# Token tower: swiglu output products behind all six gate and up blocks, six product buffers, late gelu work in other places

## The chip, the cores and the metric

One core of one Trainium2 chip runs the whole program. The metric is the device time of one execution in microseconds (us), as the median of several runs. Lower is better.

## The reference

4 x 1024 token ids go through three stages; each adds its result to the residual `h` (256 wide).

```python
h = tok(x)                             # 16 bits of an id -> three sine layers (64 wide) -> 256
h = h + attn(layernorm(h))             # the block below
h = h + ffn(layernorm(h))              # w1 to 1024, quantised piecewise-linear gelu, w2 back to 256

def attn(x):
    xn = rmsnorm(x)
    a  = 0.001 + 0.998 * sigmoid(xn Wd + bd)
    x  = x + scan(h_t = a_t * h_{t-1} + sigmoid(xn Wg + bg) * tanh(xn Wv + bv))
    xn = rmsnorm(x)
    return x + (silu(xn W_gate) * (xn W_up)) W_out      # 256 -> 768 -> 256: "the swiglu"
```

## The kernel before

The 4096 tokens are eight chunks of 512. Each engine has its own program; semaphores tie them together, and the order on each engine is written out by hand. The bodies of the loop are software-pipelined: body `i` does the front of chunk `i` (embedding, the scan's products, the scan), the swiglu and the first feed-forward product of chunk `i-1`, and the rest of the gelu and the second feed-forward product of chunk `i-2`. There are ten bodies; the third to the eighth have all three parts (those that this text calls full bodies).

A body opens, on TensorE, with the swiglu of chunk `i-1` in six blocks `f` = 0 to 5. `gate_up` (L498) makes two products of six matmuls each: gate into PSUM bank `2f % 4`, up into bank `(2f+1) % 4`. Four banks serve this, so block `f` takes the banks of block `f-2`. Per block the other engines do this:

- ScalarE (L743): `th = tanh(gate/2)`, from PSUM.
- VectorE (L965), called **sg** here: `th = (th+1) * gate`; its semaphore `sg_rdy` frees the gate bank.
- VectorE (L970), called **sw**: `sw[f % RA] = th * up`; its semaphore `sw_rdy` frees the up bank.
- TensorE `swiglu_out` (L505, matmuls on L511): adds `sw` times a block of `W_out` into two row banks. It reads a buffer of `sw`, of which there are `RA` = 3.

So the gate product of block `f` waits for sg of block `f-2`, and the up product for sw of block `f-2`.

Between these VectorE does other work. The gelu of a chunk has four quarters `q`. ScalarE makes `segments` and `grid_values` (two gelu tables at 128 x 1024, L685 and L686); VectorE makes `slopes` (L886, L888, L891) and `values` (L897, L900), and `interpolate` is one and then the other. The second feed-forward product (`down`) waits for all four quarters. Quarter 0 and slopes(1) are done in the body before; the table `LATE` says behind which block's sw the rest of chunk `i-2` stands, and `GRID` does so for ScalarE. `grid_values(3)` takes a buffer that values(1) frees. `first_stats` (L921, L926) gives the layernorm statistics of chunk `i`; GpSimd makes scales from them and then `x` (L389, four instructions), and TensorE spreads the scales over the partitions (`spread_scales`, L475), for VectorE's `scaled_sines` (L944) and its low part (L949). Behind all six output products VectorE adds the residual (L986), takes its statistics, and normalises (`third_norm`, L955); TensorE transposes that (`to_columns`, L488) behind the first two quarters of `down` (L522).

Of the kernel before, what the change touches and what calls it, by code (L numbers as in the profile page):

```python
# [38 lines left out]
STEP = ROUND / QUANT  # L39
SEG = 64  # L40
LN_EPS, RMS_EPS = 1e-5, 1e-6
RA = 3
RG = 2
RM = 3
WARM = (7, 2, 2, 2, 4)
# [1 line left out]

LATE = ((1, 1),), (), ((2, 0),), ((2, 1),), ((3, 0),), ()  # L50
GRID = ((2, 0), (2, 1)), ((3, 0),), ((3, 1),), (), (), (), ()


def tower(nc, ids, ids_rows, w_sine, w_emb, impulse, vectors, w_gvd, w_gu, w_out, f_w1, f_w2, f_b2,
# [4 lines left out]
    FS = w_out.shape[0] // P  # L59
    FF = f_w2.shape[0] // P  # L60
    FP = FF // 2
# [5 lines left out]
    with ExitStack() as ctx:  # L67
# [121 lines left out]
        s_whi = sem("weights_hi")  # L189
# [105 lines left out]
        def active(first, looped_offset):  # L295
            return 0 <= first - looped_offset < NCH
# [125 lines left out]
        def _(pe):  # L422
# [119 lines left out]
            def body(i, first, pair_):  # L542
                if active(first, 0):
                    if first == 0:
                        pe.wait_ge(loads["small"], NSMALL)
                        pe.wait_ge(s_const, 8)
                        fold_transpose()
                    wait(pe, h3_rdy, i - 1, 2, behind=1)
                    if first == 1:
                        pe.wait_ge(s_const, 9)  # L550
                    embed(i, first)
                    if first == 0:
                        fold_weights()
                if active(first, 1):
                    c = i - 1
                    wait(pe, t3_hi, c, KD)
                    wait(pe, t3_lo, c, KD)
                    if first == 1:
                        pe.wait_ge(s_whi, 2)
                        pe.wait_ge(s_wlo_v, 2 * KD)  # L560
                    for f in range(FS):
                        gate_up(i, first, f)
                        if f == 2:
                            if first == 1:
                                pe.wait_ge(s_whi, 3)
                            if active(first, 0):
                                wait(pe, h_rdy, i, 1)
                            else:
                                wait(pe, h3_rdy, c - 1, 2)
                        if f == FS - 1 and active(first, 0):  # L570
                            spread_scales(i)
                        if f >= 2:
                            swiglu_out(c, f - 2)
                if first == 0:
                    keep_warm(trb[1], WARM[1], sines3[:, 0])
                    spread_scales(i)
                if active(first, 1):
                    swiglu_out(i - 1, FS - 2)
                    swiglu_out(i - 1, FS - 1)
                if active(first, 0):  # L580
                    if first == 0:
                        pe.wait_ge(s_whi, 1)
                        pe.wait_ge(s_wlo_v, KD)
                    wait(pe, xs_hi, i, 1)
                    wait(pe, xs_lo, i, 1)
                    for n in range(NG):
                        use = GVD0 + n
                        bank_free(pe, i, first, use)
                        col = (n % 3 * KD + n // 3) * P
                        folded_product(mmb[use % 4][:], slice(col, col + P)).then_inc(gvd_mm[0], 1)  # L590
                if first == NCH + 1:
                    last_down(i)
                elif active(first, 2):
                    wait(pe, ffn_rdy, i - 2, FP)
                    down(i, first, 0)
                    down(i, first, 1)
                    if first == NCH:
                        down(i, first, 2)
                if first == 1:
                    wait(pe, h3_rdy, i - 1, 2)  # L600
                    keep_warm(rowb[1], WARM[2], sines3[:, 0])
                if active(first, 1):
                    wait(pe, xn3_rdy, i - 1, 1)
                    to_columns(xn, t4_mm)
                if first == NCH:
                    down(i, first, 3)
                elif active(first, 2) and first < NCH:
                    down(i, first, 2)
                if first == 1:
                    keep_warm(rowb[1], WARM[3], sines3[:, 0])  # L610
                if active(first, 1):
                    wait(pe, t4_hi, i - 1, KD)
                    wait(pe, t4_lo, i - 1, KD)
                    if first == 1:
                        pe.wait_ge(s_wlo_v, 2 * KD + 1)
                        pe.wait_ge(s_wlo_p, 1)
                if active(first, 0):
                    wait(pe, scan_rdy, i, KD)
                    for half in range(2):
                        for t in (2 * half, 2 * half + 1):  # L620
                            for k in range(KD):
                                mm = pe.transpose(trb[half][:, (t % 2 * KD + k) * P:(t % 2 * KD + k + 1) * P],  # L622
                                                  gate_t[:, k, t * P:(t + 1) * P], ident[:])
                        mm.then_inc(t2_mm[0], 1)
                if first == 0:
                    keep_warm(rowb[1], WARM[4], sines3[:, 0])
                for b in range(FF):
                    if active(first, 1):
                        use = FF10 + b
                        bank_free(pe, i, first, use)  # L630
                        product(mmb[use % 4][:], wf1, slice(b * P, (b + 1) * P), xtb).then_inc(f1_mm[0], 1)
                    if b == 1 and active(first, 2) and first < NCH:
                        down(i, first, 3)
                    if b == FF - 2 and active(first, 0):
                        wait(pe, xn2_rdy, i, 1)
                        to_columns(xn, t3_mm)

            iterations(pe, body)


# [164 lines left out]
        def _(dve):  # L805
# [97 lines left out]
            def interpolate(c, q):  # L903
                slopes(c, q)
                values(c, q)
# [23 lines left out]
            def body(i, first, pair_):  # L929
# [29 lines left out]
                if active(first, 1):  # L959
                    c = i - 1  # L960
                    for f in range(FS):
                        gate, up = mmb[(GU0 + 2 * f) % 4][:], mmb[(GU0 + 2 * f + 1) % 4][:]

                        wait(dve, th_rdy, c, f + 1)
                        V.scalar_tensor_tensor(out=th[:, f % 2], in0=th[:, f % 2], scalar=1.0, in1=gate, op0=ALU.add,  # L965
                                               op1=ALU.mult).then_inc(sg_rdy[0], 1)
                        wait(dve, gu_mm, c, 2 * f + 2)
                        wait(dve, sg_rdy, c, f + 1)
                        wait(dve, out_mm, c, f - RA + 1)
                        V.tensor_tensor(sw[:, f % RA], th[:, f % 2], up, ALU.mult).then_inc(sw_rdy[0], 1)  # L970
                        if f == 1 and active(first, 0):
                            first_stats()
                        if active(first, 2):
                            for q, step in LATE[f]:
                                (slopes, values)[step](i - 2, q)
                    if active(first, 0):
                        scaled_sines()
                    if active(first, 0):
                        scaled_sines_lo()
                    if active(first, 2):  # L980
                        values(i - 2, FP - 1)
                    wait(dve, stored, c, 0)
                    for half in range(2):
                        wait(dve, hx_rdy, c, 1)
                        wait(dve, out_mm, c, FS)
                        V.tensor_tensor(h3[:, 1 - parity, 2 * half:2 * half + 2].rearrange("p t d -> p (t d)"), rowb[half][:],  # L986
                                        x2[:, 2 * half:2 * half + 2].rearrange("p t d -> p (t d)"),
                                        ALU.add).then_inc(h3_rdy[0], 1)
                    wait(dve, h3_rdy, c, 2)
                    stats(lambda t: h3[:, 1 - parity, t], st3, mv3, c, st3_rdy, mv3_rdy)  # L990
                else:
                    if active(first, 0):
                        first_stats()
                        folded_lo()
                        scaled_sines()
                        scaled_sines_lo()
                        split_lo(1, st_gu, wgu, 0)
# [102 lines left out]
```

## Time and profile before

| what | value |
|---|---|
| median of three runs | 518.72 us (517.27 to 518.93) |
| the profiled execution | 517.49 us, span from first to last instruction 515.7 us |
| TensorE busy | 482.7 us, 94% of the span |
| VectorE busy | 397.2 us, 77% |
| ScalarE busy | 278.3 us, 54% |
| GpSimd busy | 120.9 us, 23% |

The engine names in the rows are PE (TensorE), PEld (its weight loads), DVE (VectorE), ACT (ScalarE), POOL (GpSimd), SP (SyncE). A matmul's row gives a modelled end, so successive matmuls overlap in the rows; their rate is read from one start to the next. "L495" is line 495 of the kernel before.

### The profile page before, as it was taken

The page shows a single profiled execution, that of the slowest core. Times are in us where ns is not written, and L with a number is a line of the kernel's source. Part 1 is how long each engine was busy: PE and PEld are TensorE (multiplying, and loading weights), DVE is VectorE, ACT ScalarE, POOL GpSimd, SP SyncE. Part 2 cuts the span into 40 slices and gives each one's busy share as a digit, 9 for nine tenths or more (in the row PEclk, how much of TensorE's full clock was granted, in tenths as well). Part 3 has the DMA queues.
Part 4 walks back from the last instruction along what each step waited for, and adds up shares of the span by engine and source line. Part 5 has one row for each costly group of instructions (what it writes and reads, how often), then busy time and mean ns, then how long its engine had stood idle before and what let it go on. Part 6 is the DMA issues. An engine that isn't in the chain of part 4 may idle for free.

```text
span 515.7 us, 6982 instructions
## 1 busy us (share of the span) xinstructions
PE 482.7 (94%) x2356; PEld 396.1 (77%) x2356; DVE 397.2 (77%) x647; ACT 278.3 (54%) x436; POOL 120.9 (23%) x150
## 2 busy tenths in 40 slices
PE   7867999889999999999999999999999999999954
PEld 4325678568898888888897889888988888789844
DVE  5845664668996899689977998789968996896595
ACT  4876412498147933685348714891478335930580
POOL 1041630221522062205121332205220621000000
PEclk8875999999999999999999999999999999999996
DMA  8600000000001000100001000100010001000101
GB/s 250 210 1 1 0 0 1 0 2 1 0 2 42 0 2 0 42 1 0 0 0 41 0 0 0 41 0 0 0 41 0 0 0 37 4 1 2 41 0 41
DMA packets 7855, 10.34 MB, mean 20 GB/s; under 512 B 733, under 2 KB 6942, under 8 KB 7838
## 3 DMA queue, kind: packets, MB, share of 16 engines
q1 hardware_dynamic: 7838, 10.12, 6.0%
q8 instruction: 9, 0.15, 0.1%
q14 instruction: 8, 0.07, 0.0%
HBM read 5.93 MB, written 4.19 MB: 20 GB/s over the span
## 4 chain that ended last, share of the span: by engine, by line
PE 77%; DVE 13%; ACT 6%; issue 1%; DMA 1%; POOL 0%; POOLq 0%; SPq 0%; DVEq 0%; ACTq 0%
PE bank L495 37%; PE bank L511 16%; PE bank L522 9%; PE bank L482 6%; PE bank L488 3%; PE bank L622 2%; PE bank L447 2%; DVE wf_lo L874 1%; DVE arena L891 1%; DVE arena L897 1%; DVE arena L888 1%; DVE arena L916 1%; DVE bank L910 1%; DVE arena L831 1%; PE bank L467 1%
## 5 line engine op out<-in xcount | busy, mean ns | idle before, releaser
L511 PE MATMUL bank<-wout,sw 128*128 128x256 f32 x384 | 88.1, 379 | 0.0
L495 PE MATMUL bank<-xt_a_hi,wgu_hi 128*128 128x512 f32 x192 | 81.3, 423 | 4.2 <-DVE xt_a_lo L880 1.8
L511 PEld LDWEIGHTS bank<-wout,sw 128*128 128x128 f32 x384 | 72.2, 190 | 10.3
L495 PE MATMUL bank<-xt_a_hi,wgu_lo 128*128 128x512 f32 x192 | 75.6, 394 | 0.0
L495 PE MATMUL bank<-xt_a_lo,wgu_hi 128*128 128x512 f32 x192 | 75.5, 393 | 0.0
L743 ACT ACTIVATE arena<-bank 128x512 f32<-128x512 f32 x48 | 28.4, 593 | 79.3 <-PE bank L495 78.9
L888 DVE TENSOR_TENSOR arena<-arena 128x1024 f32<-128x1024 f32 x32 | 44.0, 1374 | 22.3 <-ACT arena L686 22.3
L785 ACT ACTIVATE arena<-bank,vecs 128x512 int16<-128x512 f32 x64 | 42.6, 679 | 33.0 <-PE bank L495 33.0
L522 PE MATMUL bank<-wf_hi,ffn 128*128 128x256 f32 x224 | 54.5, 283 | 0.0
L522 PE MATMUL bank<-wf_lo,ffn 128*128 128x256 f32 x224 | 53.6, 279 | 0.0
L495 PE MATMUL bank<-xt_b_hi,wf_hi 128*128 128x512 f32 x128 | 52.5, 410 | 0.7
L495 PE MATMUL bank<-xt_b_hi,wf_lo 128*128 128x512 f32 x128 | 50.6, 395 | 0.0
L495 PE MATMUL bank<-xt_b_lo,wf_hi 128*128 128x512 f32 x128 | 50.6, 395 | 0.0
L770 ACT ACTIVATE arena<-bank,vecs 128x512 f32<-128x512 f32 x48 | 32.7, 688 | 26.3 <-PE bank L482 26.3
L495 PEld LDWEIGHTS bank<-xt_a_hi,wgu_hi 128*128 128x128 f32 x192 | 36.5, 190 | 13.0 <-issue 3.9
L495 PEld LDWEIGHTS bank<-xt_a_lo,wgu_hi 128*128 128x128 f32 x192 | 36.5, 190 | 7.9
L522 PEld LDWEIGHTS bank<-wf_lo,ffn 128*128 128x128 f32 x224 | 42.1, 188 | 0.5
L522 PEld LDWEIGHTS bank<-wf_hi,ffn 128*128 128x128 f32 x224 | 42.0, 188 | 0.5
L495 PEld LDWEIGHTS bank<-xt_a_hi,wgu_lo 128*128 128x128 f32 x192 | 36.4, 190 | 7.2
L965 DVE SCALAR_TENSOR_TENSOR arena<-arena,bank 128x512 f32<-128x512 f32 x48 | 32.5, 676 | 11.9 <-ACT arena L743 11.9
L891 DVE TENSOR_TENSOR arena<-arena 128x1024 f32<-128x1024 f32 x32 | 39.3, 1229 | 1.1
L897 DVE SCALAR_TENSOR_TENSOR arena<-arena 128x1024 f32<-128x1024 f32 x32 | 39.0, 1220 | 0.4
(118 smaller groups left out, 905.9 us busy)
## 6 DMA issues: line engine op xcount, KB each, us to landing
out<-arena SPq DMA_DIRECT2D x7, 512.0 KB, 2.9
arena<-f_w SPq DMA_DIRECT2D x2, 1024.0 KB, 13.0
arena<-w_gu SPq DMA_DIRECT2D x1, 1536.0 KB, 8.4
arena<-w_gvd SPq DMA_DIRECT2D x1, 768.0 KB, 5.0
arena<-w_out SPq DMA_DIRECT2D x1, 768.0 KB, 10.1
out<-arena SPq DMA_DIRECT2D x2, 256.0 KB, 2.1
arena<-ids SPq DMA_DIRECT2D x2, 128.0 KB, 3.6
arena<-w_sine SPq DMA_DIRECT2D x1, 192.0 KB, 3.8
```

Source lines behind the costliest of these rows:

```text
L482: mm = pe.matmul(dst, lhs, rhs, start=n == 0, stop=n == len(terms) - 1)
L488: mm = pe.transpose(trb[k][:, t * P:(t + 1) * P], src[:, t, k * P:(k + 1) * P], ident[:])
L495: mm = pe.matmul(dst, lhs, rhs, start=n == 0, stop=n == len(terms) - 1)
L511: mm = pe.matmul(dst, sw[:, a, rows_], wout[0][:, f, :], start=f == 0 and t % 2 == 0, stop=f == FS - 1 and t % 2 == 1, skip_group_check=True)
L522: mm = pe.matmul(mmb[use % 4][:, t % 2 * D:(t % 2 + 1) * D], ffn[:, b, t * P:(t + 1) * P], wf2[e][:, b, :], start=b == 0 and e == 0, stop= ...
L743: nc.scalar.activation(th[:, f % 2], mmb[(GU0 + 2 * f) % 4][:], ACT.Tanh, scale=0.5).then_inc(th_rdy[0], 1)
L770: nc.scalar.activation(gvd[:, g, k], mmb[(GVD0 + n) % 4][:], ACT.Tanh, bias=gvd_b[:, g, k:k + 1], scale=1.0 if g == 1 else 0.5).then_inc(g ...
L785: nc.scalar.activation(num[:, b], src, ACT.Identity, bias=f1_b[:, b:b + 1]).then_inc(num_rdy[0], 1)
L888: V.tensor_tensor(g[:, 1], g[:, 1], g[:, 0], ALU.subtract).then_inc(diff_rdy[0], 1)
L891: V.tensor_tensor(g[:, 1], g[:, 1], num2[:, q], ALU.mult).then_inc(prod_rdy[0], 1)
L897: V.scalar_tensor_tensor(out=g[:, 0], in0=g[:, 1], scalar=1.0 / SEG, in1=g[:, 0], op0=ALU.mult, op1=ALU.add).then_inc(interp_rdy[0], 1)
L965: V.scalar_tensor_tensor(out=th[:, f % 2], in0=th[:, f % 2], scalar=1.0, in1=gate, op0=ALU.add, op1=ALU.mult).then_inc(sg_rdy[0], 1)
```

## The change

Four things change. TensorE makes all twelve gate and up products first; the scale spread and the six output products follow in one run. `sw` gets six buffers. On VectorE the first statistics stand behind block 2 and not behind block 1; the late gelu work stands elsewhere: values(1) behind block 1 (was block 0), slopes(2) behind block 5 (was 2), values(2) between the scaled sines and their low part (was behind block 3), slopes(3) behind the low part (was block 4).

```diff
-RA = 3
+RA = 6
-LATE = ((1, 1),), (), ((2, 0),), ((2, 1),), ((3, 0),), ()
+LATE = (), ((1, 1),), (), (), (), ((2, 0),)
...
                     for f in range(FS):
                         gate_up(i, first, f)
-                        if f == 2:
...
-                        if f == FS - 1 and active(first, 0):
-                            spread_scales(i)
-                        if f >= 2:
-                            swiglu_out(c, f - 2)
+                    if active(first, 0):
+                        spread_scales(i)
+                        wait(pe, h_rdy, i, 1)
+                    else:
+                        wait(pe, h3_rdy, c - 1, 2)
+                    if first == 1:
+                        pe.wait_ge(s_whi, 3)
+                    for f in range(FS - 2):
+                        swiglu_out(c, f)
...
-                        if f == 1 and active(first, 0):
+                        if f == 2 and active(first, 0):
                             first_stats()
...
                     if active(first, 0):
                         scaled_sines()
+                    if active(first, 2):
+                        values(i - 2, FP - 2)
                     if active(first, 0):
                         scaled_sines_lo()
                     if active(first, 2):
-                        values(i - 2, FP - 1)
+                        interpolate(i - 2, FP - 1)
```

On TensorE, in a full body of the loop, the end of block 2's up product and what follows it; before:

```order
L495 MATMUL bank<-xt_a_lo,wgu_hi 128x512
L511 MATMUL bank<-wout,sw 128x256 [waits sw_rdy,h_rdy]
L511 MATMUL bank<-wout,sw 128x256 x3
L240 REGISTER_ALU
L495 MATMUL bank<-xt_a_hi,wgu_hi 128x512 [waits sg_rdy]
```

In the changed kernel, at the same place:

```order
L495 MATMUL bank<-xt_a_lo,wgu_hi 128x512
L240 REGISTER_ALU
L495 MATMUL bank<-xt_a_hi,wgu_hi 128x512 [waits sg_rdy]
L495 MATMUL bank<-xt_a_hi,wgu_lo 128x512
L495 MATMUL bank<-xt_a_lo,wgu_hi 128x512
```

The output product that stood ahead of the gate product of block 3, which waits for `sg_rdy`, is gone from there; the same holds for blocks 4 and 5.

On VectorE, in the same body, from sg of block 1 to sg of block 2 and the work behind that block; before:

```order
L965 SCALAR_TENSOR_TENSOR arena<-arena,bank 128x512 [waits th_rdy]
L240 REGISTER_ALU
L240 REGISTER_ALU [waits sg_rdy,gu_mm]
L970 TENSOR_TENSOR sw<-arena,bank 128x512 [waits out_mm]
...
L921 BN_STATS st<-arena 128x6 [waits h_rdy]
...
L926 BN_AGGR mv<-st 128x2 [waits st_rdy]
...
L965 SCALAR_TENSOR_TENSOR arena<-arena,bank 128x512 [waits th_rdy]
L240 REGISTER_ALU
L970 TENSOR_TENSOR sw<-arena,bank 128x512 [waits out_mm,sg_rdy,gu_mm]
...
L886 TENSOR_SCALAR arena<-arena 128x1024 [waits seg_rdy]
```

In the changed kernel, where VectorE's lines from L886 to L970 are two lower:

```order
L963 SCALAR_TENSOR_TENSOR arena<-arena,bank 128x512 [waits th_rdy]
...
L968 TENSOR_TENSOR sw<-arena,bank 128x512 [waits out_mm]
...
L895 SCALAR_TENSOR_TENSOR arena<-arena 128x1024 [waits prod_rdy]
L898 TENSOR_SCALAR ffn<-arena 128x1024 [waits interp_rdy]
...
L963 SCALAR_TENSOR_TENSOR arena<-arena,bank 128x512 [waits th_rdy]
L240 REGISTER_ALU
L240 REGISTER_ALU [waits sg_rdy,gu_mm]
L968 TENSOR_TENSOR sw<-arena,bank 128x512 [waits out_mm]
...
L919 BN_STATS st<-arena 128x6 [waits h_rdy]
```

values(1) has come between block 1 and block 2, the statistics have gone behind block 2, and block 2's sw has its register instruction between two sets of waits, as only blocks 0 and 1 had before.

On VectorE, from sw of block 5 to the residual add; before, with one part of the gelu in it:

```order
L970 TENSOR_TENSOR sw<-arena,bank 128x512 [waits out_mm,sg_rdy,gu_mm]
L240 ISA [waits xs_hi,bc_mm]
L944 TENSOR_TENSOR arena<-bank,arena 65x512 [waits t3_mm]
L949 TENSOR_TENSOR xs_lo<-arena,xs_hi 65x512 [waits xs_hi]
L897 SCALAR_TENSOR_TENSOR arena<-arena 128x1024 [waits prod_rdy]
L900 TENSOR_SCALAR ffn<-arena 128x1024 [waits interp_rdy]
L240 REGISTER_ALU
L986 TENSOR_TENSOR arena<-bank,arena 128x512 [waits out_mm,hx_rdy,stored]
```

In the changed kernel, with four parts:

```order
L968 TENSOR_TENSOR sw<-arena,bank 128x512 [waits out_mm,sg_rdy,gu_mm]
...
L884 TENSOR_SCALAR arena<-arena 128x1024 [waits seg_rdy]
L886 TENSOR_TENSOR arena<-arena 128x1024 [waits grid_rdy]
L889 TENSOR_TENSOR arena<-arena 128x1024 [waits frac_rdy,diff_rdy]
...
L942 TENSOR_TENSOR arena<-bank,arena 65x512 [waits t3_mm]
L895 SCALAR_TENSOR_TENSOR arena<-arena 128x1024 [waits prod_rdy]
L898 TENSOR_SCALAR ffn<-arena 128x1024 [waits interp_rdy]
L947 TENSOR_TENSOR xs_lo<-arena,xs_hi 65x512 [waits xs_hi]
...
L884 TENSOR_SCALAR arena<-arena 128x1024 [waits seg_rdy]
...
L986 TENSOR_TENSOR arena<-bank,arena 128x512 [waits out_mm,hx_rdy,stored]
```

slopes(2), values(2) and slopes(3) have moved here, ahead of the residual add (the rows left out at the end are the rest of slopes(3) and values(3)).

## Rows read from the trace of the kernel before

**Rows 1.** The page: granted clock in 40 slices; costliest L495 group (busy, mean ns, idle before).

```profile
PEclk8875999999999999999999999999999999999996
...
L495 PE MATMUL bank<-xt_a_hi,wgu_hi 128*128 128x512 f32 x192 | 81.3, 423 | 4.2 <-DVE xt_a_lo L880 1.8
```

**Rows 2.** Chain that ended last, 226 to 282: start us, us, what.

```profile
226.33 8.19 PE bank L495 x36
...
236.25 2.73 PE bank L495 x12
...
270.59 0.70 DVE arena L916
```

**Rows 3.** Stretches: length, busy us (count) of PE, PEld, DVE, ACT, POOL, then granted clock.

```profile
225.98:280.85 54.87, 54.75 (x288) 46.99 (x287) 45.87 (x75) 31.30 (x51) 14.91 (x17) 1.00 0.03 10
...
114.70:118.40 3.70, 3.70 (x9) 2.92 (x10) 2.68 (x3) 1.78 (x4) 0.00 (x0) 0.54 0.02 4
```

**Rows 4.** Timeline of TensorE: start, duration, instruction, [idle before <-releaser].

```profile
114.70 0.59 PE L495 MATMUL bank<-xt_a_hi,wgu_hi 128*128 128x512 f32 x1 [1.75 <-DVE xt_a_lo L880]
...
234.36 1.89 PE L511 MATMUL bank<-wout,sw 128*128 128x256 f32 x8
...
271.33 0.50 PE L495 MATMUL bank<-xt_b_hi,wf_hi 128*128 128x512 f32 x1
271.67 0.40 PE L495 MATMUL bank<-xt_b_hi,wf_lo 128*128 128x512 f32 x1
```

**Rows 5.** Timeline of ScalarE in the same body: tanh(1), grid_values(3), tanh(3).

```profile
233.06 0.57 ACT L743 ACTIVATE arena<-bank 128x512 f32<-128x512 f32 x1
...
235.82 1.06 ACT L685 ACTIVATE arena<-arena 128x1024 f32<-128x1024 int16 x1
...
237.84 0.57 ACT L743 ACTIVATE arena<-bank 128x512 f32<-128x512 f32 x1
```

**Rows 6.** Timeline of VectorE in the same body, from sg of block 1 on.

```profile
233.66 0.69 DVE L965 SCALAR_TENSOR_TENSOR arena<-arena,bank 128x512 f32<-128x512 f32 x1 [0.49 <-ACT arena L743]
234.54 0.69 DVE L970 TENSOR_TENSOR sw<-arena,bank 128x512 f32<-128x512 f32 x1 [0.19 <-PE bank L495]
235.14 1.40 DVE L921 BATCH_NORM_STATS2 st<-arena 128x6 f32<-128x256 f32 x4
...
236.94 0.65 DVE L965 SCALAR_TENSOR_TENSOR arena<-arena,bank 128x512 f32<-128x512 f32 x1
...
238.29 0.42 DVE L886 TENSOR_SCALAR arena<-arena 128x1024 int16<-128x1024 int16 x1
...
241.05 0.68 DVE L965 SCALAR_TENSOR_TENSOR arena<-arena,bank 128x512 f32<-128x512 f32 x1
...
243.67 0.94 DVE L900 TENSOR_SCALAR ffn<-arena 128x1024 fp32r<-128x1024 f32 x1
...
252.12 1.22 DVE L897 SCALAR_TENSOR_TENSOR arena<-arena 128x1024 f32<-128x1024 f32 x1
253.37 0.69 DVE L900 TENSOR_SCALAR ffn<-arena 128x1024 fp32r<-128x1024 f32 x1
253.98 1.28 DVE L986 TENSOR_TENSOR arena<-bank,arena 128x512 f32<-128x512 f32 x2
...
259.45 1.63 DVE L955 TENSOR_SCALAR arena<-arena,mv,rstd 128x256 f32<-128x256 f32 x4
```

**Rows 7.** Timeline of GpSimd: first in body 1 (no gelu work beside it), then as above.

```profile
69.63 0.20 POOL L367 TENSOR_SCALAR pin<-mv 128x4 f32<-128x4 f32 x1 [6.89 <-DVE mv L926]
...
73.01 2.16 POOL L389 TENSOR_SCALAR arena<-arena,nmean,scales 128x256 f32<-128x256 f32 x4 [0.21 <-POOL scales L381]
...
242.54 3.56 POOL L389 TENSOR_SCALAR arena<-arena,nmean,scales 128x256 f32<-128x256 f32 x4 [0.28 <-POOL scales L381]
...
272.41 2.52 POOL L410 TENSOR_TENSOR arena<-arena 128x1024 f32<-128x1024 f32 x1 [2.12 <-DVE arena L1040]
```

**Rows 8.** Timeline of VectorE, slopes(1) at the end of the body.

```profile
273.96 2.05 DVE L888 TENSOR_TENSOR arena<-arena 128x1024 f32<-128x1024 f32 x1 [1.30 <-ACT arena L686]
```

More of the change, by code:

```diff
@@ L562, in body @@
                         gate_up(i, first, f)
-                        if f == 2:
[L564 to L569, printed above, removed]
-                        if f == FS - 1 and active(first, 0):
-                            spread_scales(i)
-                        if f >= 2:
-                            swiglu_out(c, f - 2)
+                    if active(first, 0):
[7 more added lines that the diff above has]
+                        swiglu_out(c, f)
                 if first == 0:
```

## The prediction

> **What bounds the kernel now.** First the page. TensorE's granted clock is nine tenths or more from the fifth slice to the last but one [rows 1], and the stretches show a full body as 54.87 us long with TensorE busy for 54.75 of them at clock 1.00 [rows 3]. The other full bodies of the loop are alike. So TensorE's order bounds the kernel, and a body gets shorter only where TensorE waits in it. I looked for such waits in the chain that ended last. In a body it is TensorE alone but for one place, where VectorE's L916 lets a feed-forward product go [rows 2]; that place lies far behind the swiglu, and the change leaves it alone.
>
> Two more things are read off for later. A block is 2.73 us of TensorE, and the three blocks that already stand without an output product between them take 8.19 = 3 x 2.73 [rows 2]. And a handover from VectorE to TensorE costs 0.15: L916 ends at 270.59 + 0.70 = 271.29 [rows 2], the second matmul behind it stands at 271.67 [rows 4], one step of 2.73 / 12 = 0.23 earlier is 271.44.
>
> **What the change takes away from the path: nothing.** Its matmuls are the same in number. What an output product did between blocks 2 and 5 was to give VectorE 1.7 us more per block. The question is therefore whether VectorE can free the banks at 2.73 us per block. I work it out in the body that begins at 225.98; times are those of its rows.
>
> **Block 3.** TensorE is free for it at 234.36, where the first output product stood [rows 4]. It waits for sg(1), which VectorE could begin at 233.66 only [rows 6], because ScalarE gave tanh(1) late (233.06, [rows 5]); the change moves nothing ahead of that. sg(1) ends at 234.35, plus 0.15: block 3 starts at 234.50. Wait 0.14.
>
> **Block 4** waits for sg(2). sw(1) is at 234.54 and the next instruction 0.60 later [rows 6]. There values(1) now stands: from 252.12 to 253.98 it takes 1.86 [rows 6]. sg(2) starts at 237.00 and ends at 237.68; block 4 can start at 237.83. TensorE would be there at 234.50 + 2.73 = 237.23. Wait 0.60.
>
> **Block 5** waits for sg(3). From sg to sw it is 0.88 where a register instruction stands between the waits, as in block 1 [rows 6], and by the order block 2's sw now has one. So sw(2) is at 237.88, the statistics begin at 238.48 and take 1.80 (235.14 to 236.94, [rows 6]): sg(3) from 240.28 to 240.96, block 5 at 241.11. TensorE would be there at 240.56. Wait 0.55. ScalarE is not what holds it: grid_values(3) must wait for values(1) until about 237.1, and its two tables take 2.02 to the next tanh (235.82 to 237.84, [rows 5]), so tanh(3) is through by 239.7.
>
> Together TensorE waits 0.14 + 0.60 + 0.55 = 1.29 us in a body. Queued behind these gate products are the scale spread and all six output products, so the end of the swiglu is as much later. The six buffers themselves cost nothing: the wait for `out_mm` was never the last to end, and sw now runs ahead of the output products.
>
> **Then the tail on VectorE.** The last sw follows block 5's start by half a block, a handover, a tanh and the step from sg to sw: 1.37 + 0.15 + 0.57 + 0.88 = 2.97 [rows 2, 5, 6], at 244.08; the next instruction at 244.68. Ahead of the residual add now stand twice slopes (2.76 each, 238.29 to 241.05), twice values (1.86 each), and L944 and L949 (0.60 each, taken as a sw step) [rows 6]: 10.44 in all, so the add begins at 255.12 where it began at 253.98. That is 1.14 later, less than TensorE's 1.29, and would be hidden.
>
> But GpSimd reads and writes beside it. Its four L389 start 3.38 behind L367 when VectorE does no gelu work beside them, and take 2.16 (73.01 - 69.63, [rows 7]); before they fell into values(2) and took 3.56 [rows 7]. The statistics are now through at about 240.4, L367 0.15 later, so the four lie from about 243.9 to 246.1, and slopes(2) from 244.68 on runs into three of them. What such a meeting costs VectorE: L900 took 0.94 beside L389 and 0.69 without it [rows 6], 0.25 each; a longer neighbour, L410 with 2.52 us, cost L888 0.83 (2.05, [rows 8], against the 1.22 of the like L897, [rows 6, 7]). I take three times 0.25 = 0.75. From below it is 0; from above the whole 2.16.
>
> The Trainium skill, page "SBUF — State Buffer", section "SBUF: two separate sides", speaks against the change here: a VectorE instruction with two SBUF inputs and a GpSimd instruction that reads SBUF take turns at one shared port pair, which the first holds to its end. The stretched rows agree that they get in each other's way. By that rule taken strictly each of three meetings costs the whole 0.54 of an L389, 1.62 a body, and the kernel would take some 534 us.
>
> With 0.75 the add begins 1.14 + 0.75 = 1.89 later. From the add to the end of L955 VectorE is busy throughout, and L955 ends at 259.45 + 1.63 = 261.08 [rows 6]; TensorE's transposes L488 started one handover behind it, just as the two quarters of `down` ahead of them were through, so neither side has slack. They now start 1.89 later: TensorE's 1.29, and 0.60 that it waits there. Behind this both are late by the same, and no later wait changes.
>
> **The other bodies.** Five full bodies are like this: 5 x 1.89 = 9.5. The one at 114.70 runs its first nine matmuls at half clock [rows 3, 4], so TensorE comes later to block 3 than VectorE does: I put 0.8 for blocks 4 and 5 and 0.5 for the transposes, an estimate from the same steps. The second body has no late gelu work and the ninth neither statistics nor GpSimd's L389; VectorE then has room in both, and I put nothing. If that cover is gone, each costs at most a full body's 1.9.
>
> Sum: 9.5 + 1.3 = 10.8. The profiled execution took 517.5, which gives 528.3. The four times that I have (three runs and this one) lie from 517.3 to 518.9, on average 518.1; so **528.9 us**.
>
> **Rivals.**
> - *The waits for sg alone* (the L389 miss slopes(2), or cost it nothing): 5 x 1.29 + 0.8 = 7.3, 525.4 us. For it: L389's place is worked out with an uncertainty of some tenths, and in a merged row. Against it: L900's 0.94. Chance 0.2.
> - *Faster, by fewer changes of kind.* The first matmul of a triple has 423 ns in the mean [rows 1], where its neighbours have 0.40 [rows 4]. Were that time which TensorE loses when it goes from fp32 output products back to blocks, the 0.02 over 192 instructions, some 4 us, bound the gain: 514. Against it: 8.19 = 3 x 2.73, so blocks cost the same with and without an output product ahead. It decides only if the waits stay under 0.7 a body. Chance 0.05.
> - *No change*: sg(1) comes earlier than in the trace, because ScalarE is through with the embedding and grid_values(2) sooner, and the chain of sg(1) to sg(3) then fits. It would need 1.3 us there; nothing that the change moves stands ahead of tanh(1). 518 us, chance 0.07.
> - *The clock falls.* At 114.70 TensorE had been idle for 1.75 us [rows 4], and the stretch behind it shows clock 0.54 over nine matmuls [rows 3], each some 0.2 longer: 1.8 us. In six bodies that is 11 on top, 540 us. Against it: the new waits are a third of that idle time each, and the body at 225.98, which has its wait for L916, shows 1.00. The Trainium skill, page "TensorE: Matmul & The Clock Gate", section "A second HAM failure mode: psum-queue depth-cycling", tells of a kernel in which frequent short idles between groups of matmuls made the clock swing. Chance 0.04.
>
> **How the numbers follow.** My forecast has 0.64. A measurement of this kernel can tell about 0.3%, 1.6 us, from no change. Faster takes 0.05, same 0.07, slower the rest, 0.88. The range reaches down past the first rival to 523.5; upwards to 532.5, where each meeting with L389 costs about twice what I took in some bodies; outside lie the faster and the unchanged case and the clock, and a little of the forecast on either side.
>
> **What the profile after should show.** Each full body of the loop 56.8 long in place of 54.87, clock 1.00. TensorE idle ahead of the gate products of blocks 4 and 5, about half a microsecond each, released by VectorE's sg, and little or nothing ahead of block 3. VectorE without a pause from sg(1) to sg(3). Beside L389, instructions of slopes(2) stretched by some 0.25 each, 0.75 in sum. TensorE idle by 0.6 ahead of the transposes behind `third_norm`. The second and the ninth body as long as before. The prediction is wrong if sg(3) starts less than 6 us behind sg(1), if slopes(2) is not stretched, or if the residual add is not late against TensorE.

## The result and the profile after

The kernel after takes 527.51 us (median of four runs, 525.69 to 528.14), the kernel before 518.61 us (517.27 to 518.93): a ratio of 1.0177 [1.015, 1.0204], slower by 8.9 us. The profiled execution took 525.69 us, its span is 523.7 us in place of 515.7. The ratios, here and below, are taken over the fast executions, so they are not the quotients of the medians: of ten executions each in the third and the fourth experiment one took 1220.67 and 961.84 us and counts in the median alone.

The page of the kernel after: TensorE's busy share, its granted clock in 40 slices, the share of the chain by engine, and the group that answers to the one in [rows 1].

```profile
PE 486.1 (93%) x2356; PEld 394.4 (75%) x2356; DVE 398.3 (76%) x647; ACT 277.4 (53%) x436; POOL 113.9 (22%) x150
...
PEclk8985999989999999999999999999999999999988
...
PE 42%; DVE 37%; issue 10%; ACT 9%; DMA 1%; DVEq 1%; POOL 0%; POOLq 0%; ACTq 0%; SPq 0%
...
L495 PE MATMUL bank<-xt_a_hi,wgu_hi 128*128 128x512 f32 x192 | 78.6, 410 | 7.7 <-DVE arena L963 5.0
```

TensorE still has nine tenths of the span and its full clock, and yet the chain of the end now passes through VectorE for 37% of the span. The group of gate and up products is idle for 7.7 us, 5.0 of them for VectorE's sg (L963); in [rows 1] it was 4.2, and the largest part, 1.8, was another releaser's.

The stretches of the kernel after, the first three full bodies (length, busy us and count of PE, PEld, DVE, ACT, POOL, granted clock):

```profile
113.52:171.42 57.90, 57.05 (x286) 47.87 (x287) 46.27 (x76) 30.93 (x51) 13.86 (x17) 0.97 0.03 10
171.42:228.07 56.65, 55.65 (x288) 46.79 (x287) 46.10 (x74) 31.08 (x51) 13.92 (x17) 1.00 0.03 10
228.07:284.67 56.60, 55.74 (x288) 46.79 (x287) 46.10 (x75) 31.19 (x51) 13.88 (x17) 1.00 0.03 9
```

The body that answers to the 54.87 us of [rows 3] is 56.60 long, with nearly the same busy time on VectorE (46.10, was 45.87). Against the body in the same place before, the six are longer by 1.50, 1.77, 1.73, 1.52, 1.72 and 1.52 us, 9.8 together. The second and the ninth are not longer.

TensorE in the body at 228.07 (start, duration, instruction, idle before): the first two matmuls of the gate products of blocks 3, 4 and 5, then the transposes and the matmul ahead of them.

```profile
236.49 0.50 PE L495 MATMUL bank<-xt_a_hi,wgu_hi 128*128 128x512 f32 x1
236.83 0.40 PE L495 MATMUL bank<-xt_a_hi,wgu_lo 128*128 128x512 f32 x1
...
239.83 0.50 PE L495 MATMUL bank<-xt_a_hi,wgu_hi 128*128 128x512 f32 x1 [0.28 <-DVE arena L963]
240.16 0.39 PE L495 MATMUL bank<-xt_a_hi,wgu_lo 128*128 128x512 f32 x1
...
243.17 0.50 PE L495 MATMUL bank<-xt_a_hi,wgu_hi 128*128 128x512 f32 x1 [0.32 <-DVE arena L963]
243.50 0.39 PE L495 MATMUL bank<-xt_a_hi,wgu_lo 128*128 128x512 f32 x1
...
264.59 0.28 PE L522 MATMUL bank<-wf_lo,ffn 128*128 128x256 f32 x1
265.00 1.09 PE L488 MATMUL bank<-ident,arena 128*128 128x128 f32 x8
```

The starts tell more than the idle column, which counts from a modelled end: from 236.83 to 240.16 is 3.33 and from there to 243.50 is 3.34, where a block is 2.73. So about 0.6 us is lost ahead of block 4 and as much ahead of block 5. Ahead of the transposes a step of 0.12 has become 0.41. The step in the kernel before:

```profile
261.12 0.28 PE L522 MATMUL bank<-wf_lo,ffn 128*128 128x256 f32 x1
261.24 1.03 PE L488 MATMUL bank<-ident,arena 128*128 128x128 f32 x8
```

VectorE in the same body, from sg of block 1 to the residual add and on to `third_norm` (L953); it answers to [rows 6]:

```profile
235.75 0.69 DVE L963 SCALAR_TENSOR_TENSOR arena<-arena,bank 128x512 f32<-128x512 f32 x1 [2.35 <-ACT arena L741]
236.62 0.69 DVE L968 TENSOR_TENSOR sw<-arena,bank 128x512 f32<-128x512 f32 x1 [0.19 <-PE bank L495]
237.23 1.22 DVE L895 SCALAR_TENSOR_TENSOR arena<-arena 128x1024 f32<-128x1024 f32 x1
238.48 0.69 DVE L898 TENSOR_SCALAR ffn<-arena 128x1024 fp32r<-128x1024 f32 x1
239.09 0.68 DVE L963 SCALAR_TENSOR_TENSOR arena<-arena,bank 128x512 f32<-128x512 f32 x1
239.96 0.69 DVE L968 TENSOR_TENSOR sw<-arena,bank 128x512 f32<-128x512 f32 x1 [0.19 <-DVE arena L963]
240.57 1.40 DVE L919 BATCH_NORM_STATS2 st<-arena 128x6 f32<-128x256 f32 x4
...
242.46 0.65 DVE L963 SCALAR_TENSOR_TENSOR arena<-arena,bank 128x512 f32<-128x512 f32 x1
...
245.57 0.69 DVE L963 SCALAR_TENSOR_TENSOR arena<-arena,bank 128x512 f32<-128x512 f32 x1
246.35 0.69 DVE L968 TENSOR_TENSOR sw<-arena,bank 128x512 f32<-128x512 f32 x1
246.96 0.69 DVE L884 TENSOR_SCALAR arena<-arena 128x1024 int16<-128x1024 int16 x1
247.57 1.21 DVE L886 TENSOR_TENSOR arena<-arena 128x1024 f32<-128x1024 f32 x1
248.81 1.38 DVE L889 TENSOR_TENSOR arena<-arena 128x1024 f32<-128x1024 f32 x1
...
257.88 1.28 DVE L986 TENSOR_TENSOR arena<-bank,arena 128x512 f32<-128x512 f32 x2
...
263.32 1.63 DVE L953 TENSOR_SCALAR arena<-arena,mv,rstd 128x256 f32<-128x256 f32 x4
```

From sg(1) to sg(3) VectorE has no pause but those of 0.19 inside a block; values(1) and the statistics fill it. From sw(5) at 246.35 it runs without a gap to the residual add, which stands 29.81 behind the body's start, where it was 28.00 [rows 6].

ScalarE's tanh(5):

```profile
244.94 0.60 ACT L741 ACTIVATE arena<-bank 128x512 f32<-128x512 f32 x1 [2.66 <-PE bank L495]
```

GpSimd's L389 beside slopes(2) (x2 are its second and third instruction; the row after it is the third alone, the last row the fourth):

```profile
246.82 2.30 POOL L389 TENSOR_SCALAR arena<-arena,nmean,scales 128x256 f32<-128x256 f32 x2
247.35 1.77 POOL L389 TENSOR_SCALAR arena<-arena,nmean,scales 128x256 f32<-128x256 f32 x1
249.11 1.51 POOL L389 TENSOR_SCALAR arena<-arena,nmean,scales 128x256 f32<-128x256 f32 x1
```

L884 took 0.69 in place of 0.42 [rows 6] and L889 1.38 in place of some 1.22, so VectorE lost 0.43; L886 between them lost nothing, and it was GpSimd's third instruction that took 1.77.

### The profile page after: what moved, and what is told of

Read it like the earlier page. It is cut to its first block, busy times and chain, and to the rows that moved or that the text cites. A ratio compares the mean times of both kernels' runs of the same rounds, so it can differ in the third digit from the quotient of the medians.

```text
span 523.7 us, 7000 instructions
## 1 busy us (share of the span) xinstructions
PE 486.1 (93%) x2356; PEld 394.4 (75%) x2356; DVE 398.3 (76%) x647; ACT 277.4 (53%) x436; POOL 113.9 (22%) x150
## 4 chain that ended last, share of the span: by engine, by line
PE 42%; DVE 37%; issue 10%; ACT 9%; DMA 1%; DVEq 1%; POOL 0%; POOLq 0%; ACTq 0%; SPq 0%
PE bank L495 23%; DVE arena L895 5%; PE bank L522 5%; DVE arena L886 4%; PE bank L511 4%; DVE st L919 4%; DVE arena L963 3%; PE bank L488 3%; DVE arena L889 3%; DVE arena L953 2%; ACT arena L684 2%; PE bank L620 2%; DVE arena L986 2%; PE bank L482 2%; DVE arena L1011 2%
## 5 line engine op out<-in xcount | busy, mean ns | idle before, releaser
L495 PE MATMUL bank<-xt_a_hi,wgu_hi 128*128 128x512 f32 x192 | 78.6, 410 | 7.7 <-DVE arena L963 5.0
L511 PE MATMUL bank<-wout,sw 128*128 128x256 f32 x384 | 84.2, 379 | 0.0
L495 PE MATMUL bank<-xt_a_hi,wgu_lo 128*128 128x512 f32 x192 | 75.7, 394 | 0.0
L495 PE MATMUL bank<-xt_a_lo,wgu_hi 128*128 128x512 f32 x192 | 75.5, 393 | 0.0
L886 DVE TENSOR_TENSOR arena<-arena 128x1024 f32<-128x1024 f32 x32 | 44.1, 1379 | 22.4 <-ACT arena L684 22.4
L495 PEld LDWEIGHTS bank<-xt_a_hi,wgu_hi 128*128 128x128 f32 x192 | 36.4, 189 | 22.6 <-DVE arena L963 11.8
L495 PE MATMUL bank<-xt_b_hi,wf_hi 128*128 128x512 f32 x128 | 52.5, 410 | 0.7
L495 PE MATMUL bank<-xt_b_hi,wf_lo 128*128 128x512 f32 x128 | 50.6, 395 | 0.0
L495 PE MATMUL bank<-xt_b_lo,wf_hi 128*128 128x512 f32 x128 | 50.6, 395 | 0.0
L963 DVE SCALAR_TENSOR_TENSOR arena<-arena,bank 128x512 f32<-128x512 f32 x48 | 32.7, 681 | 20.2 <-ACT arena L741 19.9
L495 PEld LDWEIGHTS bank<-xt_a_lo,wgu_hi 128*128 128x128 f32 x192 | 36.5, 190 | 8.0
L495 PEld LDWEIGHTS bank<-xt_a_hi,wgu_lo 128*128 128x128 f32 x192 | 36.4, 190 | 7.0
L889 DVE TENSOR_TENSOR arena<-arena 128x1024 f32<-128x1024 f32 x32 | 40.2, 1257 | 1.1
L895 DVE SCALAR_TENSOR_TENSOR arena<-arena 128x1024 f32<-128x1024 f32 x32 | 39.0, 1220 | 0.7
```

The lines of the kernel that those rows point to most:

```text
L495: mm = pe.matmul(dst, lhs, rhs, start=n == 0, stop=n == len(terms) - 1)
L511: mm = pe.matmul(dst, sw[:, a, rows_], wout[0][:, f, :], start=f == 0 and t % 2 == 0, stop=f == FS - 1 and t % 2 == 1, skip_group_check=True)
L886: V.tensor_tensor(g[:, 1], g[:, 1], g[:, 0], ALU.subtract).then_inc(diff_rdy[0], 1)
L889: V.tensor_tensor(g[:, 1], g[:, 1], num2[:, q], ALU.mult).then_inc(prod_rdy[0], 1)
L895: V.scalar_tensor_tensor(out=g[:, 0], in0=g[:, 1], scalar=1.0 / SEG, in1=g[:, 0], op0=ALU.mult, op1=ALU.add).then_inc(interp_rdy[0], 1)
```

## The experiments

The theory: TensorE waits in a full body for sg of blocks 1 to 3 and for `third_norm`, because the output products no longer cover what VectorE does between the blocks, and because late gelu work now stands ahead of sg(2) and of the residual add. Its rivals: that the order of TensorE costs the time whatever VectorE does, that GpSimd's L389 makes the late tail, and that the clock does.

**One: TensorE's order and six buffers alone.** VectorE's work stays where it was in the kernel before.

```diff
 # the kernel after, with
-LATE = (), ((1, 1),), (), (), (), ((2, 0),)
+LATE = ((1, 1),), (), ((2, 0),), ((2, 1),), ((3, 0),), ()
 # first_stats again behind block 1, only values(3) ahead of the residual add
```

> TensorE's part alone (output products behind all six blocks, six buffers), VectorE's deal as before. Theory (VectorE's chain from sg(1) to sg(3) sets when blocks 4 and 5 begin): the statistics behind block 1 and slopes(2) behind block 2 hold sg(2) and sg(3); TensorE waits 0.1, 0.5 and 1.5 us ahead of blocks 3, 4 and 5, some 2.1 a full body, and the residual add is not late against TensorE: about 530 us, a little slower than the whole change. Rival one (the run of like products itself costs or gains, whatever VectorE does): as the whole change, 527.5. Rival two (the new deal is what costs): as before, 518.6.

Measured: 529.42 us beside 517.24 for the kernel before, a ratio of 1.0225 [1.0204, 1.0247]. The gate product of block 5 in the body at 231.38:

```profile
247.28 0.50 PE L495 MATMUL bank<-xt_a_hi,wgu_hi 128*128 128x512 f32 x1 [1.21 <-DVE arena L963]
```

sg(3) on VectorE and what stands ahead of it:

```profile
243.79 0.42 DVE L884 TENSOR_SCALAR arena<-arena 128x1024 int16<-128x1024 int16 x1
244.13 1.22 DVE L886 TENSOR_TENSOR arena<-arena 128x1024 f32<-128x1024 f32 x1
245.38 1.25 DVE L889 TENSOR_TENSOR arena<-arena 128x1024 f32<-128x1024 f32 x1
246.55 0.68 DVE L963 SCALAR_TENSOR_TENSOR arena<-arena,bank 128x512 f32<-128x512 f32 x1
```

slopes(2) stands ahead of sg(3), and without the output products between the blocks TensorE waits for it: block 5 starts 16.02 behind the body's start and block 4 11.78, so 1.51 is lost there at once, more than ahead of blocks 4 and 5 of the kernel after together. The body is 2.2 longer, all of it ahead of the gate products; the residual add is on time. The time hardly parts this from rival one (the intervals of the two ratios touch at 1.0204), but the place of the wait does. So TensorE's order takes time as long as VectorE's work stands where it stood, and the new place of the late work gives some of it back (8.9 in place of 12.2).

**Two: the deal of VectorE's work alone**, with the order of TensorE as before (and six buffers).

```diff
 # the kernel before, with
-RA = 3
+RA = 6
-LATE = ((1, 1),), (), ((2, 0),), ((2, 1),), ((3, 0),), ()
+LATE = (), ((1, 1),), (), (), (), ((2, 0),)
 # first_stats behind block 2; values(2) and interpolate(3) as in the kernel after
```

> VectorE's new deal and six buffers alone, TensorE's order as before. Theory: no wait ahead of blocks 4 and 5, but now sw(5) comes as late as before and 10.4 us of VectorE work stand between it and the residual add: the scan's products wait some 3 us for the low part of the sines, the transposes some 7 us in all, so a full body is about 7 us longer: 560 to 575 us, the upper end if the clock falls in these waits. Rival (TensorE's order is what costs): 518.6.

Measured: 561.79 us, 1.0854 [1.0809, 1.0899]. The transposes of the body at 178.97:

```profile
219.54 1.09 PE L488 MATMUL bank<-ident,arena 128*128 128x128 f32 x8 [2.91 <-DVE arena L955]
```

Two stretches behind them (the granted clock is the third number from the end):

```profile
219.60:222.00 2.40, 2.40 (x16) 2.40 (x17) 2.21 (x3) 1.09 (x2) 0.00 (x0) 0.73 0.00 0
222.00:225.00 3.00, 3.00 (x18) 2.97 (x18) 1.91 (x4) 0.00 (x0) 0.00 (x0) 0.65 0.02 5
```

With output products between the blocks VectorE idles there, and the four parts of the gelu still stand ahead of the residual add, which comes 5.4 late; TensorE idles 2.91 us for it, and 1.04 ahead of the scan's products, where I had put some 3. Behind that idle time the granted clock is 0.73 and then 0.65, a mixture of its two levels of 1.2 and 2.4 GHz. It does not always fall so: two bodies on, TensorE idles 2.91 again (until 341.53), and the whole of that body has 1.00:

```profile
300.95:361.19 60.24, 55.45 (x288) 46.85 (x287) 45.97 (x74) 31.19 (x51) 12.33 (x17) 1.00 0.03 9
```

What decides stays open. The first of these bodies is 6.8 longer, the next two 5.4. sw(5) came at 22.0 behind the body's start and not as late as before (23.5), as I had assumed; hence the lower part of what I expected. Neither half of the change helps by itself, and the two together cost less than either.

**Three: values(1) back behind block 0**, everything else as in the kernel after. This takes from sg(2) and sg(3) what stood ahead of them.

```diff
-LATE = (), ((1, 1),), (), (), (), ((2, 0),)
+LATE = ((1, 1),), (), (), (), (), ((2, 0),)
```

> The whole change, but values(1) stands behind block 0 again. Theory: sg(2) no longer has values(1) ahead of it, and grid_values(3) starts earlier; the waits ahead of blocks 4 and 5 go, 0.1 is left ahead of block 3. The residual add still stands behind all four late parts and is late by 0.3 to 0.5 us against before. About 520.3 us (519 to 522). Rival (the waits come from the pace of 2.73 us a block, whatever stands there): 526 or more.

Measured: 518.44 us, 1.0017 [1.0003, 1.0031], below the range that I gave. The body in the same place as a stretch, as above:

```profile
228.21:283.57 55.36, 55.11 (x288) 46.93 (x287) 46.17 (x75) 31.32 (x51) 12.95 (x17) 1.00 0.03 9
```

In it blocks 4 and 5 start 2.74 and 2.72 behind the block ahead (their second matmuls stand at 239.71 and 242.43, that of block 3 at 236.97): their waits are gone, and with them 1.24 of the 1.73 us of a body. What is left, 0.49, is the 0.14 ahead of block 3 and 0.35 at the transposes. In the profiled execution the six bodies are 2.4 longer than before, close to what I had put; the median shows 1.2, and the difference stays open.

**Four: values(1) behind block 0 and slopes(2) behind block 3**, ahead of sg(4), for which no gate product waits.

```diff
-LATE = (), ((1, 1),), (), (), (), ((2, 0),)
+LATE = ((1, 1),), (), (), ((2, 0),), (), ()
```

> As the run before this one, and slopes(2) stands behind block 3 rather than block 5. Theory: sg(4) and sg(5) free no bank that a block of this body needs, so slopes(2) there holds nobody, and the tail ahead of the residual add is 2.8 us shorter: the add waits for the output products again. About 518.7 us, no change against before. Rival (any gelu work among the blocks costs): 522 or more.

Measured: 518.82 us, 1.0019 [1.0001, 1.0036]. The body in the same place:

```profile
227.50:282.52 55.02, 54.91 (x289) 46.93 (x287) 46.31 (x75) 31.31 (x51) 15.21 (x17) 1.00 0.03 10
```

VectorE's L898 of values(2):

```profile
248.98 0.94 DVE L898 TENSOR_SCALAR ffn<-arena 128x1024 fp32r<-128x1024 f32 x1
```

and the fourth of GpSimd's L389, which it meets:

```profile
247.40 1.98 POOL L389 TENSOR_SCALAR arena<-arena,nmean,scales 128x256 f32<-128x256 f32 x1
```

The body is 0.15 longer than before, which is the 0.14 ahead of block 3. TensorE's new order is thus nearly free once nothing late stands ahead of sg(2), sg(3) or the residual add. It wins nothing either.

**Five: the wait in the chain before.** [Rows 2] show one wait of TensorE in a full body, for VectorE's L916. Here the last quarter of `down` stands one product earlier, in the kernel before.

```diff
-                    if b == 1 and active(first, 2) and first < NCH:
+                    if b == 0 and active(first, 2) and first < NCH:
                         down(i, first, 3)
```

> The kernel before, with the last quarter of the second feed-forward product one gate of the first feed-forward product earlier (behind its first block of six matmuls, not its second). Theory: the one wait that stands on TensorE's path in a full body is that for L916, which follows this quarter; with one product more behind it (1.4 us) the wait of about 0.4 us is covered, six times: 2.3 us less, some 515 us beside 517.2 (about 0.45% faster). Rival (the two steps on VectorE come later for other reasons, or ScalarE's later step falls on the path): no change.

Measured: 514.33 us (513.69 to 515.4) beside 517.39, a ratio of 0.9935 [0.9912, 0.9958]. The body in the same place:

```profile
225.59:280.07 54.48, 54.48 (x288) 47.02 (x287) 47.19 (x75) 31.32 (x51) 14.79 (x17) 1.00 0.03 10
```

VectorE's first instruction of slopes(1):

```profile
271.44 2.40 DVE L886 TENSOR_SCALAR arena<-arena 128x1024 int16<-128x1024 int16 x1 [0.37 <-ACT arena L677]
```

and GpSimd's L410 beside it:

```profile
271.15 2.41 POOL L410 TENSOR_TENSOR arena<-arena 128x1024 f32<-128x1024 f32 x1 [1.25 <-DVE arena L1040]
```

A body is 0.39 shorter and TensorE is busy in all of it. Of the 3.1 us in the medians the six bodies hold 2.4; where the rest comes from was not followed up. This kernel beats both the kernel before and the kernel after, the former by 0.65%.

**Six: the kernel after without GpSimd's L389**, but for the first body. It leaves out `x` of the embedding in the other bodies, so that nothing runs on GpSimd beside slopes(2).

```diff
-                    for t in range(NT):
+                    for t in range(NT) if first == 0 else ():
```

> The whole change, but GpSimd makes the four L389 instructions (x of the chunk) in the first body alone; in the others a small instruction on 4 columns stands there and the x of the first chunk is used, so that part of the computation is left out. Theory: slopes(2) behind block 5 is no longer stretched beside L389 (the profile of the change shows it longer by some 0.4 us in all), the residual add and with it the transposes start that much earlier: a full body 0.4 us shorter, 2.2 us in six: some 524 beside 526.5 for the whole change. Rival (only the waits ahead of blocks 4 and 5 count, the tail is hidden): no difference from the whole change.

Measured: 524.93 us, 1.0139 [1.0115, 1.0164]. slopes(2) on VectorE (two lines were added, so L886 to L891 are slopes here and L490 the transposes):

```profile
247.23 0.42 DVE L886 TENSOR_SCALAR arena<-arena 128x1024 int16<-128x1024 int16 x1
247.56 1.22 DVE L888 TENSOR_TENSOR arena<-arena 128x1024 f32<-128x1024 f32 x1
248.82 1.22 DVE L891 TENSOR_TENSOR arena<-arena 128x1024 f32<-128x1024 f32 x1
```

The transposes and the matmul ahead of them:

```profile
264.86 0.28 PE L524 MATMUL bank<-wf_lo,ffn 128*128 128x256 f32 x1
264.98 1.04 PE L490 MATMUL bank<-ident,arena 128*128 128x128 f32 x8
```

slopes(2) is not stretched, and the transposes follow the matmul ahead of them by its own step of 0.12: the wait behind `third_norm` is gone. The body at 228.33 is 56.26 long, 1.39 more than before, which is TensorE's waits for sg alone. L389 costs the kernel after 0.34 a body. It is the body that shows this: the ratio's interval overlaps that of the whole change, [1.015, 1.0204].

**Seven: four and five together**, the kernel of the fourth experiment with the edit of the fifth.

```diff
-LATE = (), ((1, 1),), (), (), (), ((2, 0),)
+LATE = ((1, 1),), (), (), ((2, 0),), (), ()
...
-                    if b == 1 and active(first, 2) and first < NCH:
+                    if b == 0 and active(first, 2) and first < NCH:
```

> The changed kernel with the deal of the fourth run (values(1) behind block 0, slopes(2) behind block 3) and the last quarter earlier as in the fifth. Theory: as the fifth run, less good by the 0.1 us a body that blocks 3 and 4 still wait: 515.5. Rival (the output products in one run have a gain of their own that the waits hid): faster than the fifth run by more than 1 us.

Measured: 514.14 us, 0.9947 [0.9929, 0.9966]. Its two bodies from 170.96 and 225.54 are 54.58 and 54.66, where those of five are 54.49 and 54.48. The medians cannot tell the two kernels apart; the bodies say that TensorE's new order adds nothing to the gain.

## Why the prediction was right, and where its terms were off

The direction and the mechanism were as predicted, and 527.51 lies 1.4 below the 528.9 of the forecast. The change itself was put at 10.8 and measured as 8.9; the median of the kernel before, 518.61 where I had 518.1, makes the time look closer than that. Step by step, in us from the body's start (before 225.98, after 228.07; the start of a block is its second matmul's row less one step of 0.23, as in the prediction):

| step | before | predicted | after |
|---|---|---|---|
| block 3 | TensorE free at 8.38 | 8.52 | 8.53 |
| block 4 | - | 11.85 | 11.86 |
| block 5 | - | 15.13 | 15.20 |
| sw(5) | - | 18.10 | 18.28 |
| residual add | 28.00 | 29.89 | 29.81 |
| end of `third_norm` | 35.10 | 36.99 | 36.88 |

**The waits for sg** were right: 1.37 in place of 1.29, the 0.07 ahead of block 5 being the statistics, 1.89 from 240.57 to 242.46 and not 1.80. The third experiment took values(1) away from ahead of sg(2), and the waits for blocks 4 and 5 went with it.

**The step from block 5 to sw(5)** was mis-sized: 2.97 predicted, 3.08 measured. tanh(5) at 244.94 stands 1.67 behind the block's start at 243.27, so the handover from TensorE to ScalarE, counted from six steps of a matmul (1.37), is 0.30 and not the 0.15 that I had read between VectorE and TensorE; sg follows tanh by 0.63, not 0.57; sw follows sg by 0.78 and not by 0.88: the order of the changed kernel gives this sw one set of waits, without a register instruction inside it, and the prediction had used the step of block 1. With block 5's 0.07 sw(5) is 0.18 late against the prediction.

**The collision with L389** was mis-sized the other way: 0.75 predicted, 0.43 measured. It was to cost VectorE 0.25 in each of three meetings. Two stretched it, by 0.27 and 0.16, and in the third GpSimd waited. L389 itself came about where it was expected, 18.21 behind the body's start for some 17.9. The sixth experiment showed what 0.43 is worth: 0.34 a body. The error was to take L900's 0.25 as the price of a meeting. Where VectorE is the one that waits, the price is what is left of the GpSimd instruction when VectorE's comes, as six meetings show. Row of the kernel before, GpSimd's first L389 by itself:

```profile
242.54 1.52 POOL L389 TENSOR_SCALAR arena<-arena,nmean,scales 128x256 f32<-128x256 f32 x1 [0.28 <-POOL scales L381]
```

| VectorE | kernel | left of GpSimd's | VectorE longer by |
|---|---|---|---|
| L900 at 243.67 [rows 6] | before | 0.39 of L389 | 0.25 |
| L888 at 273.96 [rows 7, 8] | before | 0.97 of L410 | 0.83 |
| L884 at 246.96 | after | 0.41 of L389 (the second, 0.55 long) | 0.27 |
| L889 at 248.81 | after | 0.31 of L389 | 0.16 |
| L898 at 248.98 | four | 0.40 of L389 | 0.25 |
| L886 at 271.44 | five | 2.12 of L410 | 1.98 |

Each time VectorE loses the rest less 0.14 or 0.15. The Trainium skill, page "SBUF — State Buffer", section "SBUF: two separate sides", says that of a GpSimd instruction and a VectorE instruction that needs the shared port pair the one that starts first keeps the pair for its whole instruction. These six rows agree, and the prediction had applied it wrongly: three times the whole 0.54 of an L389 would follow only if each of VectorE's instructions came at the very start of one of GpSimd's. Two meetings do not agree if the start is read from the rows. The third L389 of the kernel after begins at 247.35, 0.22 ahead of L886, and the L389 at 247.40 of the fourth experiment 0.34 ahead of VectorE's L895 at 247.74; yet both times GpSimd waited, and VectorE took its usual 1.21. What decides who goes first there stays open.

**The tail.** The add was to come 1.89 late and came 1.81 late: +0.18 and -0.32, and 0.06 more in the four parts of the gelu. Two errors nearly cancel here, which is luck. TensorE, 1.37 late, loses 0.36 at the transposes (1.73 less 1.37; 0.29 is the step ahead of them, the rest they take themselves) and not 0.60.

**The other bodies.** The third was longer by 1.50, for 1.3 predicted; blocks 4 and 5 took 1.14 of it (0.30 and 0.84) for 0.8, the transposes 0.36 for 0.5. The five others were to be longer by 1.89 each, 9.5; they were by 8.3, and two of them by 1.52 only: there sg(1) came 0.09 sooner (7.59) and the statistics took 1.80 again, so sg(3) came at 14.21 behind the start and not at 14.39. What makes the statistics take 1.80 in one body and 1.89 in the next stays open. The sum over the bodies is 9.8 for 10.8 predicted.

**Outside the bodies** the prediction had nothing, and the span of the profiled execution holds 1.8 less: the second body starts at 57.51 for 58.51, is itself 0.18 shorter, and from the ninth body on it is 0.6 less. The start of the second body lies between 57.51 and 60.24 in the nine profiled executions, and the change leaves the work ahead of it alone, so that part is likely scatter, though 57.51 is the lowest of the nine; the 0.6 at the end was not followed up.

**The rivals.** That the L389 miss slopes(2) is the sixth experiment: 524.93, for 525.4 predicted of that case. That fewer changes of kind on TensorE make it faster is refuted: with its waits gone the new order gave 518.82 and not 514. The unchanged case fell since sg(1) did not come earlier (7.68 behind the start, as in [rows 6]). The clock stayed at 1.00 in the full bodies but the first of them, which has 0.97 as in the kernel before; TensorE's idle times in them are 0.28, 0.32 and less by the rows of the body at 228.07, and 0.54 at most (at 129.89).

## What to carry to other kernels

An engine that is busy for 94% of the span can gain only what it waits; read those waits in the chain, one by one, before moving its work, as the one wait for L916 gave 3.1 us, 2.4 of them in the six bodies, where the reorder had nothing to win. Work that stands between two products of the bound engine is cover for the slower chain beside it: when it is moved away, work out anew, in order, what stands ahead of each instruction that frees a bank, because slopes(2) behind block 2, which cost nothing in the kernel before, cost 1.51 in a body of the first experiment. Where two engines collide, price a meeting by what is left of the instruction under way, not by an average stretch, and allow for either engine being the one that waits.

## What the runs showed of the hardware

In the six meetings of the table VectorE's instruction, one of the gelu each time, waited for the rest of GpSimd's, however long: an L886 of 0.42 us took 2.40 beside an L410 of 2.41. The other way round GpSimd's L389 took 1.77 in place of 0.55 while VectorE's L886 ran its usual 1.21, though the L389 begins first by its row. The handover from TensorE to ScalarE, worked out from six steps of a matmul, took 0.30 where that from VectorE to TensorE took 0.15. Short idle times of TensorE in the kernel after, the longest of 0.54 (at 129.89), left the granted clock at 1.00; one of 2.91 in the second experiment was followed by 0.73 and 0.65, another of 2.91 in the same run by 1.00.
